# Decoder layer on one core: operands cleared earlier, expert weights split in the second pass, key copy and end of routing on GpSimd, a new order on every engine

## Chip, cores, metric

The kernel runs on one core of a Trainium2 chip. The metric is device time in microseconds (us), median of three runs. The engines are TensorE (PE, with its weight loads as PEld), VectorE (DVE), ScalarE (ACT), GpSimd (POOL) and SyncE (SP), whose queue issues all transfers here.

## What is computed

A decoder layer over x of 32 batches x 128 tokens x 256 channels and a context of the same shape, in float32, with 16 heads of 16 channels, and eight experts of which two count for each token:

```python
def _L0_attn_ref(X_embed, Wq, bq, Wk, bk, Wv, bv, Wo, bo):
    ...
    Q = X_embed @ Wq + bq
    K = X_embed @ Wk + bk
    V = X_embed @ Wv + bv
    ...                                 # reshape to 16 heads, scale Q and K by 1/16
    scores = jnp.einsum('neax,nebx->neab', Q, K)
    A = jax.nn.softmax(scores, axis=2)
    Out = jnp.einsum('neab,neax->neax', A, V)
    ...
def _L0_ffn_ref(hidden_states, router_w, expert_weights):
    ...
    probs = jax.nn.softmax(logits, axis=-1)
    topk_vals, topk_idx = jax.lax.top_k(probs, K_TOP)
    topk_w = topk_vals / (topk_vals.sum(-1, keepdims=True) + 1e-06)
    expert_out = jnp.einsum('nh,eho->eno', x, expert_weights)
    ...
    out = ((combined + remap_bias) * weights).sum(axis=0)
...
x = x + _L0_attn_ref(_layernorm(x, axis=-1), ...)
x = x + _L0_xattn_ref(_layernorm(x, axis=-1), ctx_1024, ctx_1024, ...)
x = x + _L0_ffn_ref(_layernorm(x, axis=-1), ...)
```

The first attention needs only the sum of each attention column, since A and V meet in the same token. The second one is a common softmax attention over the context, with a mask of a 64-token neighbourhood on either side.

## The kernel before

**Stages.** The 32 batches are 16 groups of two. Five stages work on a group: PROJECT (first norm, q1, k1, v1), SELF (first attention), CROSS (second attention), ROUTE (its output projection, the third norm, the router, half of the experts) and EXPERTS (the other half and the store). The program runs through 20 passes; in pass i stage s works on group i - s, so a full pass (4 to 15) works on five groups. Passes 5 to 15 are one hardware loop (`pipeline()`), the others are written out.

**Order.** Each engine has a list of calls at the end of its `iteration(i)`, the same list in every pass, and works through it in that order; semaphores tie the engines together. An engine whose next instruction waits does nothing else. `BANK_USERS` lists what uses the seven PSUM banks, in PE's order, and which bank each has; `freed_before()` makes PE wait for the reader of the bank's last user.

**Two parts of a number.** Each product has three terms of high and low parts: ACT rounds a value (`high...`, `split_high()`), DVE subtracts that from the value (`low...`, `split_low()`). Weights are split so in the first pass, those of the experts too (four pieces of 1024 columns): `split_later()` on ACT and on DVE.

**Heads.** `k_split` and `q_split` are laid out by head with six transfers each on SP's queue (`lay_k1()`, `lay_q1()` for the first attention, `lay_k2()`, `lay_q2()` for the second). Their targets are cleared once by GpSimd's `clear_operands()`, and SP waits for four of these clears before its first such transfer. The keys of the first attention go to `ks1_in`, and DVE's `lay_k1()` copies them in another order to `ks1`, 2048 elements a partition. PE's `self_scores(0)` waits for that copy (`k1_laid`) and for q.

**Units.** Both attentions have eight units of two heads. Self: `self_scores(u)` on PE, `self_max(u)` on DVE, `self_exps(u)` on ACT, `self_invert(u)` on DVE, `self_weights(u)` on PE; then `copy_w_row()` on DVE, `spread_w()` on SP, `weigh_v()` on GpSimd, and `turn_o1()` on PE. Cross: `cross_scores(u)`, `cross_max(u)` (four masked maxima), `cross_exps(u)`, `cross_turn(u)` on PE, `copy_turned(u)` on ACT for even units and DVE for odd ones, `cross_attend(u)` on PE.

**Routing.** DVE takes a chain of small steps from `route_total()` to `route_done()`, each behind a wait for the one before (`stepped(n)`): share, largest, its place, the same for the second, the weights `r_w`, the coefficients `r_c` and `r_bias`. ACT's `base()` then writes x2 plus `r_bias` to y, and `sum_first()` on DVE and `scale_second()` on ACT with `sum_second()` on GpSimd add the experts' outputs to it. A product of an expert is in two halves, `experts_half(h)`, of three matmuls of 512 columns.

**Norms.** DVE's statistics, GpSimd's `deviation1()` to `deviation3()`, DVE's `normalize1()` to `normalize3()`, PE's `turn_h...()`. GpSimd's `residual1()` and `residual2()` add biases; SP's `load_x()` waits for `residual1()`.

## Time and profile before

| | before |
|---|---|
| median of 3 runs | 776.54 us (774.23 to 776.77) |
| profiled execution, its own time | 776.02 us |
| its span | 774.2 us |
| mean granted clock of TensorE | 0.963 of full speed |
| PE busy | 684.5 us, 88% of the span |
| weight loads busy | 571.7 us, 74% |
| DVE busy | 639.4 us, 83% |
| ACT busy | 594.8 us, 77% |
| GpSimd busy | 209.6 us, 27% |

The median is of runs without a profile; the profiled execution's own time is compared with its span, the time from its first to its last instruction. Busy times are shares of the whole span; the passes at both ends work on fewer than five groups. In timelines L is a line of the kernel, then the operation, output<-input and count; a bracket gives the idle time ahead and what ended it.

### The profile page before, as it was taken

To read this page: it belongs to the slowest core of one execution; us is meant where nothing else is said; L and a number is where in the kernel's file an instruction comes from. 1 tells how busy PE (TensorE), PEld (TensorE's weight loads), DVE (VectorE), ACT (ScalarE), POOL (GpSimd) and SP (SyncE) were. 2 spreads that over 40 slices of the span, in tenths; PEclk is the share of its full clock that TensorE was granted. 3 is DMA by queue.
4 is the path that set the end of the run, shared out by engine and by line. 5 is a ranking of instruction groups with operands and counts; after the bars stand their busy time and mean duration, and the time that the engine had idled before them with its cause. 6 is when DMAs were issued, how large, how long until landed. Compare 5 with 4: busy or idle time off the path is not lost.

```text
span 774.2 us, 21156 instructions
## 1 busy us (share of the span) xinstructions
PE 684.5 (88%) x5954; PEld 571.7 (74%) x5954; DVE 639.4 (83%) x2519; ACT 594.8 (77%) x2610; POOL 209.6 (27%) x296
## 2 busy tenths in 40 slices
PE   3167788999999999999999999999999999989777
PEld 3156676888878787878878787878888787867565
DVE  3736898888888998988888999988888889876743
ACT  3554888787888889787878888897878888884722
POOL 4412020231414131321414140422314141313133
PEclk9667999999999999999999999999999999999888
DMA  6604343233342333223242433322232423312000
GB/s 181 186 14 126 102 114 107 65 84 97 83 124 81 109 96 96 73 81 96 63 122 81 119 85 109 82 82 81 76 101 82 123 81 109 83 30 79 19 1 27
DMA packets 79337, 68.68 MB, mean 89 GB/s; under 512 B 12984, under 2 KB 79296, under 8 KB 79296
## 3 DMA queue, kind: packets, MB, share of 16 engines
q1 hardware_dynamic: 79296, 68.20, 31.6%
q8 instruction: 18, 0.29, 0.2%
q14 instruction: 23, 0.19, 0.1%
HBM read 13.38 MB, written 4.19 MB: 23 GB/s over the span
## 4 chain that ended last, share of the span: by engine, by line
PE 57%; DVE 18%; issue 8%; ACT 7%; SPq 5%; DMA 3%; POOL 2%; DVEq 0%; ACTq 0%; POOLq 0%
PE bank L1430 24%; PE bank L1302 7%; DVE bank L885 7%; PE bank L1290 7%; PE bank L1375 4%; PE bank L1280 4%; PE bank L1331 4%; PE bank L1391 4%; DVE nmax L885 3%; ACT space L590 3%; SPq L365 2%; PE small L1349 2%; ACT space L664 1%; SPq L419 1%; DVE v L1072 1%
## 5 line engine op out<-in xcount | busy, mean ns | idle before, releaser
L590 ACT ACTIVATE space<-bank,nmax 128x128 f32<-128x128 f32 x1024 | 362.3, 413 | 17.1 <-PE small L1349 8.0
L590 ACT ACTIVATION_READ_ACCUMULATOR space<-bank,nmax 128x1 f32 x1024 | 259.2, 254 | 0.0
L1430 PE MATMUL bank<-w_experts,turned_h 128*128 128x512 f32 x768 | 211.0, 410 | 1.3 <-ACT r_exp L681 1.0
L1430 PEld LDWEIGHTS bank<-w_experts,turned_h 128*128 128x128 f32 x768 | 138.7, 193 | 31.5 <-issue 7.1
L885 DVE CUSTOM_DVE_ANT_0 bank<-bank,mask 128x128 f32<-128x128 f32 x512 | 132.0, 321 | 8.3 <-PE bank L1363 5.9
L516 POOL TENSOR_TENSOR space<-space 128x256 f32<-128x256 f32 x128 | 94.9, 742 | 56.5 <-ACT space L664 44.8
L1375 PE MATMUL bank<-ident,space 128*128 128x128 f32 x512 | 80.6, 281 | 13.3 <-ACT space L590 7.2
L832 DVE TENSOR_REDUCE nmax<-bank 128x4 f32<-128x512 f32 x128 | 86.0, 673 | 3.0 <-PE bank L1331 3.0
L1375 PEld LDWEIGHTS bank<-ident,space 128*128 128x128 f32 x512 | 59.6, 143 | 27.4 <-issue 12.5
L909 DVE SCALAR_TENSOR_TENSOR space<-bank,r_c,space 128x256 f32<-128x256 f32 x128 | 61.3, 479 | 22.0 <-ACT space L674 12.2
L664 ACT ACTIVATE space<-bank,r_c 128x256 f32<-128x256 f32 x128 | 54.4, 484 | 22.6 <-PE bank L1430 22.6
L885 DVE DVE_READ_ACCUMULATOR2_ANT nmax<- 128x1 f32 x512 | 71.4, 139 | 0.0
L1363 PE MATMUL bank<-ks,qs 128*128 128x256 f32 x256 | 56.8, 318 | 15.5 <-DVE q_split L806 13.6
L1290 PE MATMUL bank<-turned_in,w_k 128*128 128x256 f32 x384 | 59.4, 301 | 10.0 <-DVE w_v L791 5.6
L1331 PE MATMUL bank<-qs,ks 128*128 128x256 f32 x256 | 49.3, 321 | 19.0 <-DMA qs<-q_split 17.2
L473 POOL TENSOR_TENSOR x_o<-x_in,brow 128x512 f32<-128x512 f32 x16 | 20.6, 1284 | 156.4 <-DVE stats L813 148.5
L1290 PEld LDWEIGHTS bank<-turned_in,w_k 128*128 128x128 f32 x384 | 51.9, 201 | 13.1 <-DVE w_v L791 6.0
L1302 PE MATMUL bank<-w_o,turned_o 128*128 128x256 f32 x384 | 57.8, 294 | 4.1 <-DVE turned_o L1022 2.5
L468 POOL TENSOR_SCALAR rstd<-moments 128x2 f32<-128x2 f32 x48 | 10.5, 218 | 184.4 <-DVE moments L819 184.4
L537 POOL TENSOR_TENSOR o<-v,w_tok 128x512 f32<-128x512 f32 x16 | 16.9, 1059 | 155.0 <-DMA w_tok<-w_row 155.0
L1302 PE MATMUL bank<-w_v,turned_in 128*128 128x256 f32 x384 | 58.6, 289 | 0.0
L1363 PEld LDWEIGHTS bank<-ks,qs 128*128 128x128 f32 x256 | 38.4, 195 | 25.3 <-DVE q_split L806 16.4
(116 smaller groups left out, 1257.5 us busy)
## 6 DMA issues: line engine op xcount, KB each, us to landing
qs<-q_split SPq DMA_DIRECT2D x192, 128.0 KB, 2.5
ks_in<-k_split SPq DMA_DIRECT2D x96, 128.0 KB, 2.4
ks<-k_split SPq DMA_DIRECT2D x96, 128.0 KB, 2.4
x_in<-in_x SPq DMA_DIRECT2D x16, 256.0 KB, 2.7
c_in<-in_ctx SPq DMA_DIRECT2D x16, 256.0 KB, 3.0
out<-space SPq DMA_DIRECT2D x16, 256.0 KB, 2.2
space<-in_L_ffn_expert_weights SPq DMA_DIRECT2D x3, 512.0 KB, 6.8
w_tok<-w_row SPq DMA_DIRECT2D x64, 4.0 KB
```

The lines of the kernel that those rows point to most:

```text
L516: nc.gpsimd.tensor_tensor(y[:, 1, :], y[:, 1, :], scaled[:, e % 4, :], ALU.add)\
L590: last = nc.scalar.activation(e[:, u % SLOTS, hh, b, :], scores[:, col:col + P], ACT.Exp, bias=nmax[:, u, hh * PAIR + b:hh * PAIR + b + 1] ...
L664: nc.scalar.activation(scaled[:, e % 4, :], bank[:, bank_of(f"f{2 * q + 1}"), (e % 2) * D:(e % 2 + 1) * D], ACT.Copy, scale=r_c[:, 1, e:e ...
L832: nc.vector.tensor_reduce(nmax[:, u, :], scores.rearrange("p (s a) -> p s a", a=P), AX.X, ALU.max, negate=True).then_inc(maxed, 1)
L885: last = nc.vector.tensor_tensor_reduce(block, block, mask[:], 1.0, MASKED, ALU.add, ALU.min, nmax2[:, u, s:s + 1])
L909: nc.vector.scalar_tensor_tensor(out=y[:, 0, :], in0=bank[:, bank_of(f"f{2 * q}"), (e % 2) * D:(e % 2 + 1) * D], scalar=r_c[:, 0, e:e + 1] ...
L1290: last = nc.tensor.matmul(bank[:, bank_of(name), m * TOK2:(m + 1) * TOK2], weights[:, wp, c, m * P:(m + 1) * P], turned[:, xp, c, :], star ...
L1302: last = nc.tensor.matmul(bank[:, bank_of(name), b * D:(b + 1) * D], turned[:, xp, c, b * TOK:(b + 1) * TOK], weights[:, wp, b, c, :] if l ...
L1331: last = nc.tensor.matmul(bank[:, bank_of(f"s{u}"), hh * TOK2:(hh + 1) * TOK2], ks1[:, e, :], qs1[:, :, :, t:t + 8], start=True, stop=True)
L1363: last = nc.tensor.matmul(bank[:, bank_of(f"c{u}"), hh * TOK2:(hh + 1) * TOK2], qs2[:, e, :], ks2[:, :, e, :], start=True, stop=True)
L1375: last = nc.tensor.transpose(bank[:, bank_of(f"t{u}"), col:col + P], e2[:, u % SLOTS, hh, b, :], ident[:])
L1430: last = nc.tensor.matmul(bank[:, bank_of(f"f{f}"), :], turned_h3[:, xp, c, b * TOK:(b + 1) * TOK], WE[:, wp, c, col:col + 2 * D], start=( ...
```

## The change

- GpSimd: `clear_operands()` moves ahead of the sums; `clear_v2()` goes to the second pass, ahead of which `lay_k1()` and, new, `route_weights()`, `route_spread()`, `route_sum()` and `base()` stand. These are DVE's key copy, DVE's last routing steps and ACT's base.
- DVE: these steps go; two `tensor_tensor` become `scalar_tensor_tensor` with a factor of 1.0 (`route_key()`, `low_o2()`).
- The experts' weights are split by `split_experts()` in the second pass (SELF), on ACT at its end and on DVE ahead of `cross_max(7)`.
- ACT: `split_later()` stands ahead of `high_k1()` and `high_q1()`.
- SP: `load_context()` and `lay_k1()` move ahead of `store()`.
- PE, ACT, DVE: a new order, with new banks.

```diff
-    ("turn_ctx", CROSS, 2), ("s0", SELF, 4), ("s1", SELF, 5), ("s2", SELF, 0), ("s3", SELF, 6),
+    ("turn_ctx", CROSS, 3), ("s0", SELF, 2), ("s1", SELF, 6), ("turn_h2", CROSS, 4), ("f4", EXPERTS, 0),
...
-    ("logits", ROUTE, 2), ("k1", PROJECT, 3), ("c0", CROSS, 1), ("c1", CROSS, 0), ("q1", PROJECT, 4),
...
-    ("c6", CROSS, 5), ("t3", CROSS, 2), ("c7", CROSS, 6), ("t4", CROSS, 3), ("f0", ROUTE, 2), ("o1", SELF, 0),
...
+    ("logits", ROUTE, 1), ("c1", CROSS, 3), ("k1", PROJECT, 4), ("c2", CROSS, 6), ("c3", CROSS, 2),
...
+    ("t3", CROSS, 3), ("f0", ROUTE, 6), ("c7", CROSS, 3), ("t4", CROSS, 4), ("o1", SELF, 0), ("f1", ROUTE, 4),
...
                 lay_k2()
                 lay_q2()
+                load_context()
                 spread_w()
+                lay_k1()
                 store()
-                lay_k1()
-                load_context()
                 lay_q1()
                 load_x()
...
+                def lay_k1():
+
+                    if active(i, PROJECT):
+                        wait_alone(pool, laid["k1"], MOVES * 16 * (gp + 1))
+                        wait_alone(pool, self_scored, UNITS * gp)
+                        nc.gpsimd.tensor_copy(ks1[:].rearrange("r e (g t) -> r e g t", t=8),
+                                              ks1_in[:].rearrange("r g (e t) -> r e g t", t=8)).then_inc(k1_laid, 1)
+
+                def route_weights():
+
+                    if active(i, ROUTE):
+                        pool.wait_ge(r_step, 15 * (gr + 1))
+                        nc.gpsimd.tensor_tensor(r_w[:], r_top[:], r_rnorm[:].unsqueeze(2).to_broadcast([P, PAIR, 2]), ALU.mult)\
+                            .then_inc(r_tail, 1)
...
+                def route_sum():
+
+                    if active(i, ROUTE):
+                        wait_alone(pool, first_summed, EX * gr)
+                        wait_alone(pool, second_scaled, EX * gr)
+                        pool.wait_ge(r_tail, 4 * gr + 4)
+                        nc.gpsimd.tensor_tensor(r_c[:], r_wh[0][:], r_wh[1][:], ALU.add).then_inc(routed, 1)
+                        nc.gpsimd.tensor_tensor(r_bias[:], r_pw[:, :, 0], r_pw[:, :, 1], ALU.add).then_inc(bias_routed, 1)
+
+                def base():
+
+                    if active(i, ROUTE):
+                        wait_alone(pool, bias_routed, gr + 1)
+                        wait_alone(pool, stored, 16 * gr)
+                        for b in range(PAIR):
+                            last = nc.gpsimd.tensor_scalar(y[:, b, :], x2[:, b, :], r_bias[:, b:b + 1], None, ALU.add)
+                        last.then_inc(base_ready, 1)
...
                 deviation1()
                 deviation3()
+                clear_operands()
                 sum_second()
+                weigh_v()
                 residual2()
-                weigh_v()
+                lay_k1()
+                route_weights()
+                route_spread()
+                route_sum()
+                clear_v2()
+                base()
                 residual1()
                 deviation2()
-                clear_operands()
-                clear_v2()
...
+                def split_experts():
+
+                    if isinstance(i, int) and i == SELF:
                         act.wait_ge(experts_in, 2 * C * 16)
                         for k in range(2 * C):
                             nc.scalar.activation(e_half(0, k), e_raw[k], ACT.Copy).then_inc(w_high, 1)
...
-                STEPS = 18
+                STEPS = 15
...
-                        nc.vector.tensor_tensor(r_key[:], r_eq[:], falling[:], ALU.mult).then_inc(r_step, 1)
+                        nc.vector.scalar_tensor_tensor(out=r_key[:], in0=r_eq[:], scalar=1.0, in1=falling[:], op0=ALU.mult,
+                                                       op1=ALU.mult).then_inc(r_step, 1)
```

**GpSimd, a written-out full pass (pass 4)**, before, from the experts' sums (`space<-space`) on; `o<-v,w_tok` is `weigh_v()`, `x_o` a residual, `rstd` a deviation:

```order
L516 TENSOR_TENSOR space<-space 128x256 x8
L473 TENSOR_TENSOR x_o<-x,brow 128x512
L537 TENSOR_TENSOR o<-v,w_tok 128x512
L473 TENSOR_TENSOR x_o<-x_in,brow 128x512
L468 TENSOR_SCALAR rstd<-moments 128x2
L470 TENSOR_TENSOR rstd<-rstd,minus_half 128x2
```

The same place now:

```order
L579 TENSOR_TENSOR o<-v,w_tok 128x512
L473 TENSOR_TENSOR x_o<-x,brow 128x512
L536 COPY ks<-ks_in 128x2048
L543 TENSOR_TENSOR r_w<-r_top,r_rnorm 128x4
L550 TENSOR_TENSOR r_pw<-r_top,r_w 128x4
L552 TENSOR_TENSOR r_eq<-r_hot,r_w 128x16
L552 TENSOR_TENSOR r_wh<-r_hot,r_w 128x16
L561 TENSOR_TENSOR r_c<-r_eq,r_wh 128x16
L562 TENSOR_TENSOR r_bias<-r_pw 128x2
L570 TENSOR_SCALAR space<-x,r_bias 128x256 x2
L473 TENSOR_TENSOR x_o<-x_in,brow 128x512
```

The key copy, six small steps and the base stand between the two residuals.

**DVE, the end of the second round of routing in the same pass**, before (`L1141` is `add_x1()`, `L894` a `copy_turned()`):

```order
L956 TENSOR_TENSOR r_key<-r_eq,falling 128x16
L962 TENSOR_REDUCE r_first<-r_key 128x2
L1180 COPY ks<-ks_in 128x2048
L968 TENSOR_TENSOR r_hot<-falling,r_first 128x16
L981 SCALAR_TENSOR_TENSOR r_norm<-r_top 128x2
L988 RECIPROCAL r_rnorm<-r_norm 128x2
L1141 TENSOR_TENSOR x<-bank,x_o 128x512
L994 TENSOR_TENSOR r_w<-r_top,r_rnorm 128x4
L894 COPY space<-bank 128x512
```

And now (`L840` is `low_o1()`; the ISA rows between are `cross_max(6)`, one of its four maxima shown):

```order
L997 TENSOR_TENSOR r_eq<-r_rest,r_top 128x16
L840 TENSOR_TENSOR turned_o<-bank,turned_o 128x512
L1004 SCALAR_TENSOR_TENSOR r_key<-r_eq,falling 128x16
L1011 TENSOR_REDUCE r_first<-r_key 128x2
L1017 TENSOR_TENSOR r_hot<-falling,r_first 128x16
L1030 SCALAR_TENSOR_TENSOR r_norm<-r_top 128x2
L931 ISA bank,nmax<-bank,mask 128x128
L931 ISA nmax 128x1
```

The key copy is gone, and the last two `cross_max()` units stand behind `r_hot` instead of ahead of it.

**PE, the middle of that pass**, before (`L1290` with `w_q` is `project_q1()`, `L1349` the self weights, `L1363` cross scores, `L1375` cross turns, `L1302` with `w_v` is `project_v1()`):

```order
L1409 MATMUL bank<-router_t,turned_h 128x8 x12
L1290 MATMUL bank<-turned_in,w_k 128x256 x6
L1363 MATMUL bank<-ks,qs 128x256 x2
L1290 MATMUL bank<-turned_in,w_k 128x256 x6
L1363 MATMUL bank<-ks,qs 128x256 x2
L1290 MATMUL bank<-turned_in,w_q 128x256 x12
L1349 MATMUL small<-space,rsum 32x128 x12
L1363 MATMUL bank<-ks,qs 128x256 x4
L1302 MATMUL bank<-w_v,turned_in 128x256 x6
L1375 MATMUL bank<-ident,space 128x128 x4
L1363 MATMUL bank<-ks,qs 128x256 x4
```

And now:

```order
L1421 MATMUL bank<-router_t,turned_h 128x8 x12
L1375 MATMUL bank<-ks,qs 128x256 x2
L1302 MATMUL bank<-turned_in,w_k 128x256 x6
L1375 MATMUL bank<-ks,qs 128x256 x2
L1361 MATMUL small<-space,rsum 32x128 x8
L1302 MATMUL bank<-turned_in,w_k 128x256 x6
L1375 MATMUL bank<-ks,qs 128x256 x2
L1302 MATMUL bank<-turned_in,w_q 128x256 x12
L1387 MATMUL bank<-ident,space 128x128 x8
L1314 MATMUL bank<-w_v,turned_in 128x256 x6
L1375 MATMUL bank<-ks,qs 128x256 x2
L1314 MATMUL bank<-w_v,turned_in 128x256 x6
```

The last self weights stand before k1's second half, not behind q1, and the first two cross turns stand together behind q1.

## Rows read from the trace of the kernel before

**Rows 1.** Stretches (ends, length, busy PE, PEld, DVE, ACT, POOL, clock, DMA, GB/s): two full passes.

```profile
145.20:188.07 42.87, 41.19 (x374) 34.78 (x374) 38.87 (x157) 36.27 (x162) 12.26 (x17) 1.00 0.34 94
...
618.38:661.36 42.98, 41.21 (x374) 34.76 (x374) 38.74 (x157) 36.27 (x162) 12.26 (x17) 1.00 0.31 86
```

**Rows 2.** Timeline of PE in one pass (start, us, what [idle before it]).

```profile
384.09 0.63 PE L1375 MATMUL bank<-ident,space 128*128 128x128 f32 x4 [0.29 <-ACT space L590]
...
385.92 0.50 PE L1363 MATMUL bank<-ks,qs 128*128 128x256 f32 x2 [0.97 <-DVE q_split L806]
...
390.08 0.63 PE L1375 MATMUL bank<-ident,space 128*128 128x128 f32 x4 [0.52 <-DVE v L842]
```

**Rows 3.** Timeline of DVE in the same pass.

```profile
387.50 0.78 DVE L968 TENSOR_TENSOR r_hot<-falling,r_first 128x16 f32<-128x16 f32 x1
...
392.08 0.28 DVE L885 CUSTOM_DVE_ANT_0 bank<-bank,mask 128x128 f32<-128x128 f32 x1
...
393.04 0.14 DVE L885 DVE_READ_ACCUMULATOR2_ANT nmax<- 128x1 f32 x1
...
393.62 1.23 DVE L1180 CAST ks<-ks_in 128x2048 fp32r<-128x2048 f32 x1
394.76 0.17 DVE L968 TENSOR_TENSOR r_hot<-falling,r_first 128x16 f32<-128x16 f32 x1
```

**Rows 4.** Timeline of GpSimd in the same pass.

```profile
387.20 1.06 POOL L537 TENSOR_TENSOR o<-v,w_tok 128x512 f32<-128x512 f32 x1 [8.20 <-DMA w_tok<-w_row]
```

**Rows 5.** SP's queue in the same pass: start and time of issuing.

```profile
383.29 2.68 SPq L419 DMA_DIRECT2D w_tok<-w_row  x4
...
387.11 3.84 SPq L365 DMA_DIRECT2D ks_in<-k_split  x6
```

**Rows 6.** The page, part 6: the key transfers: count, KB, us to landing.

```profile
ks_in<-k_split SPq DMA_DIRECT2D x96, 128.0 KB, 2.4
```

**Rows 7.** The page, part 5: GpSimd's additions of 256 and 512 elements.

```profile
L516 POOL TENSOR_TENSOR space<-space 128x256 f32<-128x256 f32 x128 | 94.9, 742 | 56.5 <-ACT space L664 44.8
...
L473 POOL TENSOR_TENSOR x_o<-x_in,brow 128x512 f32<-128x512 f32 x16 | 20.6, 1284 | 156.4 <-DVE stats L813 148.5
```

**Rows 8.** Timeline of GpSimd in the first pass.

```profile
15.04 1.80 POOL L529 MEMSET ks_in<- 128x2048 f32 x1
...
31.33 0.95 POOL L523 MEMSET v<- 128x1024 f32 x1 [4.92 <-DVE w_experts L867]
```

**Rows 9.** Timeline of ACT in the first pass.

```profile
16.58 0.84 ACT L581 ACTIVATE k_split<-bank,bcol 128x256 fp32r<-128x256 f32 x2 [6.67 <-PE bank L1290]
...
19.46 0.63 ACT L563 ACTIVATE w_o<-space 128x512 fp32r<-128x512 f32 x1 [0.53 <-DMA x_o<-in_L_xattn_Wv]
...
23.20 0.62 ACT L563 ACTIVATE w_o<-x 128x512 fp32r<-128x512 f32 x1
```

**Rows 10.** SP's queue in the first pass.

```profile
25.61 3.82 SPq L365 DMA_DIRECT2D ks_in<-k_split  x6
```

**Rows 11.** Timeline of DVE, end of first and of second pass.

```profile
30.05 1.22 DVE L867 TENSOR_TENSOR w_experts<-v,w_experts 128x1024 fp32r<-128x1024 f32 x1
31.31 2.05 DVE L1180 CAST ks<-ks_in 128x2048 fp32r<-128x2048 f32 x1
...
52.40 0.29 DVE L1111 COPY w_row<-small 128x128 f32<-128x128 f32 x1 [0.98 <-PE small L1349]
```

**Rows 12.** Timeline of PE: second pass begins; third pass's `turn_h2()`.

```profile
35.23 2.07 PE L1331 MATMUL bank<-qs,ks 128*128 128x256 f32 x8 [15.26 <-DMA qs<-q_split]
...
68.17 1.12 PE L1280 MATMUL bank<-ident,h 128*128 128x128 f32 x4 [0.58 <-DVE h L826]
```

**Rows 13.** Timeline of PE in the last pass but one.

```profile
742.12 1.80 PE L1302 MATMUL bank<-w_o,turned_o 128*128 128x256 f32 x12 [2.52 <-DVE turned_o L1022]
743.72 7.25 PE L1430 MATMUL bank<-w_experts,turned_h 128*128 128x512 f32 x24
...
755.79 13.64 PE L1430 MATMUL bank<-w_experts,turned_h 128*128 128x512 f32 x48 [1.00 <-ACT r_exp L681]
```

More of the change, by code:

```diff
@@ L529, in clear_operands, with route_spread @@
                             nc.gpsimd.memset(s, 0.0).then_inc(zeros_ready, 1)
+                def lay_k1():
[9 more added lines that the diff above has]
+                            .then_inc(r_tail, 1)
+                def route_spread():
+                    if active(i, ROUTE):
+                        pool.wait_ge(r_tail, 4 * gr + 1)
+                        nc.gpsimd.tensor_tensor(r_pw[:], r_top[:], r_w[:], ALU.mult).then_inc(r_tail, 1)
+                        for j in range(2):
+                            nc.gpsimd.tensor_tensor(r_wh[j][:], r_hot[j][:], r_w[:, :, j:j + 1].to_broadcast([P, PAIR, EX]), ALU.mult)\
+                                .then_inc(r_tail, 1)
+                def route_sum():
[6 more added lines that the diff above has]
+                def base():
+                    if active(i, ROUTE):
+                        wait_alone(pool, bias_routed, gr + 1)
[3 more added lines that the diff above has]
+                        last.then_inc(base_ready, 1)
                 def weigh_v():
@@ L607, in split_later @@
                         split_high(names[FIRST_WEIGHTS:])
+                def split_experts():
+                    if isinstance(i, int) and i == SELF:
                         act.wait_ge(experts_in, 2 * C * 16)
@@ L666, in scale_second @@
                                              scale=r_c[:, 1, e:e + 1]).then_inc(second_scaled, 1)
-                def base():
-                    if active(i, ROUTE):
-                        act.wait_ge(routed, gr + 1)
-                        wait(act, stored, 16 * gr)
-                        for b in range(PAIR):
-                            last = nc.scalar.activation(y[:, b, :], x2[:, b, :], ACT.Identity, bias=r_bias[:, b:b + 1])
-                        last.then_inc(base_ready, 1)
                 def router_exps():
@@ L767, in iteration @@
                 copy_turned(2)
+                high_o1()
                 cross_exps(4)
-                high_o1()
                 cross_exps(5)
+                copy_turned(4)
                 cross_exps(6)
                 cross_exps(7)
-                copy_turned(4)
-                base()
+                scale_second(0)
+                copy_turned(6)
                 spread_r()
-                copy_turned(6)
-                scale_second(0)
+                copy_r()
                 scale_second(1)
-                copy_r()
+                split_experts()
             pipeline(act, iteration)
@@ L861, in split_later, with split_experts @@
                             .then_inc(router_ready, 1)
+                def split_experts():
+                    if isinstance(i, int) and i == SELF:
                         dve.wait_ge(falling_ready, EX)
@@ L942, in route_top @@
                         stepped(2 + 6 * j)
+                        if j == 0:
+                            wait(dve, routed, gr)
                         nc.vector.tensor_reduce(r_top[:, :, j], (r_p, r_rest)[j][:], AX.X, ALU.max).then_inc(r_step, 1)
@@ L1204, in iteration @@
                 normalize3()
-                normalize1()
+                sum_first(3)
+                self_invert(3)
+                self_invert(4)
+                add_v2()
+                scale_biases()
                 self_max(6)
-                self_invert(3)
-                sum_first(3)
-                self_invert(4)
+                self_invert(5)
+                low_h3()
                 self_max(7)
-                low_h3()
                 low_h1()
-                add_v2()
-                router_max()
-                route_total()
-                self_invert(5)
-                split_first()
                 cross_max(0)
                 self_invert(6)
+                router_max()
+                split_first()
+                self_invert(7)
+                cross_max(1)
+                route_total()
                 route_share()
-                self_invert(7)
+                copy_w_row()
                 route_top(0)
-                cross_max(1)
+                cross_max(2)
                 route_equal(0)
+                cross_max(3)
+                route_key(0)
                 low_k1()
-                route_key(0)
-                copy_w_row()
-                cross_max(2)
-                cross_max(3)
+                copy_turned(1)
+                route_place(0)
                 low_q1()
                 cross_max(4)
-                route_place(0)
-                copy_turned(1)
+                split_later()
+                add_v1()
                 route_hot(0)
@@ L1551, in iteration @@
                 cross_scores(4)
-                cross_scores(5)
-                cross_turn(1)
                 project_v1(1)
                 cross_attend(0)
+                cross_attend(1)
                 cross_turn(2)
+                cross_scores(5)
                 turn_o1()
                 cross_scores(6)
-                turn_router()
-                cross_attend(1)
                 cross_turn(3)
+                experts_half(0)
+                experts_half(1)
                 cross_attend(2)
+                cross_attend(3)
```

152 lines of the change are left out of this document (60 added, 92 removed).

## Prediction

> **What bounds the kernel now.** I read the busy time by stretches first. From 145 to 661 us stand twelve full passes of 43.0 us, the first and last of them in [rows 1]: the clock is 1.00 (the 2.4 GHz level), PE is busy 41.2 of 43.0 us, DVE 38.8, ACT 36.3, GpSimd 12.3. So PE is the bound, and has about 1.8 us of waits. The timeline names all of them: 0.29 for an exponential, 0.97 for DVE's low part of q, 0.52 for DVE's bias of v [rows 2], together 1.78. That is the most that better order can give in a pass, unless PE's own work shrinks, which it does not: the matmuls are the same in number and shape. DVE is nearly as full, and it works in program order, so what matters about the moves to GpSimd is whether DVE, which PE waited for twice, gets its time back.
>
> The next view is DVE against GpSimd. A small `r_hot` product, 0.17 us in one place, took 0.78 us in another [rows 3], and it ended at 388.28, when the `weigh_v()` product on GpSimd (387.20 to 388.26) did [rows 4]. DVE's `TENSOR_TENSOR` with both inputs in SBUF stood still until GpSimd's operation was over. The trace has a second case: DVE's CAST of the keys took 2.05 us at 31.31 where it takes 1.23 elsewhere, beside a GpSimd memset of 0.95 [rows 3, 8, 11].
>
> **The change, part by part.** Times inside a pass are on the clock of the pass shown, which starts at 359.6.
>
> *PE's order, full passes.* The same products; I follow the new order with the spacings of the old one. The three waits go: the scores of unit 5 had q1's bank and waited for `low_q1()`, and now have another; unit 3's turn has v1's bank still, but `add_v1()` now comes before `cross_max(5)` and not after it; and units 0 and 1 are turned when their exponentials, now ahead of `high_k1()`, are over. Floor 41.1 us for a pass: busy 41.2, give or take 0.2 for other neighbours. Saved: 1.9 at most.
>
> *DVE's work.* It loses the key copy, 1.14 us from its start to the next start [rows 3], and seven small steps of routing (0.17 each as `r_hot` in [rows 3], half of it overlapped), some 1.9 in all. ACT loses two activations. Both only loosen engines that are not the bound.
>
> *The key copy on GpSimd.* No row shows a one-input copy of 2048 elements there. Below: the memset of the same size, 1.80 us [rows 8]; it writes but reads nothing. Above: GpSimd's additions of two inputs, 742 ns for 256 elements and 1284 for 512 [rows 7], so 2.1 ns an element, 4.5 us for 2048. The copy has one stream in and one out, nearest to the memset; I take d = 2.2 us. When does it start? The weights of units 5 to 7, which stood behind all of `project_q1()`, now stand before the second half of k1, so `w_row` and SP's four issues of it come 1.8 earlier than 383.29, at 381.5; they take 2.7, the six key transfers 3.8 [rows 5], the store no longer between them, and the last of them, begun at 387.4, lands 2.4 later [rows 6]. The copy starts near 390.0 (SP's own order leaves 0.2). And DVE? The second `route_hot()` was at 394.76; the key copy (1.14) and two maxima units of 0.96 each (392.08 to 393.04) no longer stand ahead of it [rows 3], and some 0.8 of PE's waits are gone: 390.9. So it falls inside the copy, and by the row of 387.50 DVE stands until 390.0 + d = 392.2, 1.3 us. Queued behind it are the last two maxima, `add_x1()` and `copy_turned(5)`; ACT's exponentials 6 and 7 wait for the maxima, PE's `cross_attend(5)` for the copy. By my count `copy_turned(5)` would be ready 0.5 before PE needs it, so PE stands 0.8. A pass: 41.1 + 0.8 = 41.9, against 43.0 a gain of 1.1, **twelve times: 13.2**.
>
> The Trainium skill says the same of the mechanism ("SBUF — State Buffer", Who interferes with whom): a DVE instruction with two SBUF inputs contends with a GpSimd instruction that reads SBUF, and the second one fully blocks; [rows 3, 4] agree. It speaks against moving elementwise work to GpSimd next to such steps. On the price of the copy its page "GPSIMD Engine Reference", 3.1, gives 1.03 cycles an element for a simple body and 1.8 for its best general loop at 1.2 GHz; as estimates 1.8 and 3.1 us for 2048. By the first a pass would be about 41.5 and the kernel near 750, by the second 42.8 and near 766.
>
> *End of routing and base on GpSimd.* Six steps at 0.2 to 0.3 (the line through [rows 7] begins at 0.2) and two additions of a scalar to 256 elements at about 0.5, between the 0.4 of the memset's rate and the 0.74 of two inputs, all of them behind DVE's last maxima: the base is ready some 4.8 after the copy's end, near 397.0, and `sum_first(0)` comes on DVE at about 396.9. Hidden; uncovered it costs its lateness one for one.
>
> *Start.* The clears began at 15.04 [rows 8], behind an addition that waits for a bias; they now stand ahead of it, some 9 us earlier. But ACT now takes all later weights before k1's high part: k1 was written at 16.58, those weights run from 19.46 to 23.82 [rows 9], so k1 is out at 24.6. SP began the key transfers at 25.61, when the zeros were there [rows 10]; now 24.7. So one gate takes the place of another, and the first scores (35.23 [rows 12]) come 0.9 earlier, not 9: the experts' split that left this stretch was in its shadow. The key copy on GpSimd must end by 34.3: 30.5 + 2.2 does. x of the next group is loaded later, behind GpSimd's copy and addition; DVE's statistics then stand ahead of a maximum for about as long as ACT is still busy.
>
> *Second pass.* Weights 6 and 7 stand before half of k1 and all of q1, so `w_row` (52.40 [rows 11]) comes 4 us sooner, the start's 0.9 among them. Behind it the expert split now stands on DVE before `add_x1()`: four of 1.22 [rows 11], 4.9, of which some 3 lie beside PE's output projection (12 matmuls took 1.6 in [rows 13], at the lower clock level nearly twice that). 4 - 4.9 + 3 = 2.1, and 0.3 for a clearing of v on GpSimd ahead of the deviation: **1.8** at the third pass's `turn_h2()`, 68.17 [rows 12].
>
> *Other partly full passes* (2, 3, 16, 17): the same order with slack elsewhere, 1.0 each, **4**.
>
> *Last but one pass.* Six expert products now stand before the output projection, where PE stood 2.52, so 18 and not 24 follow it (24 took 7.1, 743.72 to 750.8 [rows 13]): 1.8 sooner for `turn_h3()`, of which I keep 1.5. And f0 no longer has the bank of the logits, which cost 1.00 [rows 13]. GpSimd's longer end of routing is covered by the 13.6 us of expert products. **2.5**.
>
> **Sum:** 13.2 + 1.8 + 4 + 2.5 = 21.5 us. The profiled execution took 776.02 with a span of 774.2, so about 754.5; the median, 776.54, stands 0.5 above it: **755**.
>
> **Rivals.**
> - *No lock in the way* (20 in 100): the keys land a microsecond later, or DVE comes sooner, and the second `route_hot()` slips in ahead; or a one-input copy does not block. For it: 0.9 us is all that separates them, and my count of 15 instructions can be off by that. A pass is 41.1 to 41.2: 12 x 1.85 = 22, with the ends 8.3: 746.
> - *The ends alone gain* (15): d near 3, or a new wait of about 1 us in a pass that I did not see, such as `high_k1()` behind two exponentials. A pass is 42.7 to 42.9: 2 + 8 = 10: 767.
> - *The slow copy* (13): d = 4.5. DVE stands 3.6, PE 3.1, a pass is 44.2: 14 slower, the start loses its 0.9 and 2 more at the statistics, other ends keep 5: about 785 to 788. It decides from d = 3.3, where the stall equals the three waits that went. Against it: there is one input, not two.
> - My forecast, 52.
>
> **Numbers.** A measurement here tells about 0.3%, 2.3 us, from no change. The forecast's own bounds are d from 1.8 to 2.7, 750 to 762. The range takes in the rivals at 746 and 767 with some slack: 743 to 771. Faster: 20 + 52 and most of 15, less what is cut off near zero, 0.83; same 0.04; slower 0.13.
>
> **What the new profile would show.** A full pass of 41.9 with PE's busy time at 41.1; one wait of PE near the pass's end, released by DVE's copy of unit 5; GpSimd's copy of the keys at about 2.2 us and the second `r_hot` at over 1 us, ending with it; the three waits of [rows 2] gone. First scores at 34.3, the key transfers from 24.7; the wait of 1.00 before the last 48 expert products gone. I am wrong if the copy takes over 3 us, if `r_hot` is 0.17 beside it, or if PE's busy time in a pass is over 41.5.

## The result, and the profile after

The changed kernel took **753.76 us** (median of four runs, 751.88 to 755.42) beside 776.0 for the kernel before on the same chip: ratio 0.9716, 95% interval 0.9684 to 0.9748. The forecast was 755. The profiled execution took 754.81 with a span of 753.0. Its page, engine by engine (busy time, share of the span, instructions):

```profile
span 753.0 us, 21180 instructions
...
PE 677.4 (90%) x5954; PEld 571.7 (76%) x5954; DVE 634.8 (84%) x2391; ACT 588.8 (78%) x2578; POOL 291.0 (39%) x440
```

Where a pass begins is read from the timeline of PE: the four transposes of `turn_h2()`, right behind those of the context. With these starts the two spans divide like this (us):

| stretch | before | after | gained | forecast |
|---|---|---|---|---|
| start and first two passes, to the third pass's `turn_h2()` | 68.17 | 69.36 | -1.2 | 1.8 |
| passes 2 and 3 | 77.93 | 73.71 | 4.2 | 2 |
| passes 4 to 15 | 516.18 | 499.15 | 17.0 | 13.2 |
| from pass 16 to the end | 111.92 | 110.78 | 1.1 | 4.5 |
| span | 774.2 | 753.0 | 21.2 | 21.5 |

The total fits far better than its terms, and that is luck: two of them were too high by 3 each, and two too low by 4 and 2.

Two full passes by stretches (ends, length, then busy PE, PEld, DVE, ACT, POOL, clock, DMA, GB/s; against [rows 1]):

```profile
350.21:391.95 41.74, 40.92 (x374) 34.73 (x373) 38.26 (x149) 36.01 (x161) 17.22 (x26) 1.00 0.34 95
143.07:183.95 40.88, 40.56 (x374) 34.72 (x372) 36.58 (x148) 36.02 (x161) 17.19 (x26) 1.00 0.36 98
```

There are two kinds. The first two full passes took 40.88 and 40.85, the ten behind them 41.74 on average ((642.22 - 224.80) / 10). The timeline shows what tells them apart. Of the slow kind, GpSimd, DVE and PE:

```profile
380.35 1.90 POOL L536 CAST ks<-ks_in 128x2048 fp32r<-128x2048 f32 x1 [2.65 <-DMA ks_in<-k_split]
...
385.21 1.86 POOL L570 TENSOR_SCALAR space<-x,r_bias 128x256 f32<-128x256 f32 x2 [0.46 <-POOL r_bias L562]
```

```profile
380.38 0.17 DVE L1011 TENSOR_REDUCE r_first<-r_key 128x2 f32<-128x16 f32 x1
380.58 1.70 DVE L1017 TENSOR_TENSOR r_hot<-falling,r_first 128x16 f32<-128x16 f32 x1
...
387.18 1.00 DVE L955 SCALAR_TENSOR_TENSOR space<-bank,r_c,space 128x256 f32<-128x256 f32 x2 [0.49 <-POOL space L570]
```

```profile
427.34 0.42 PE L1403 MATMUL bank<-space,v 128*32 128x128 f32 x8 [0.84 <-DVE space L940]
```

The copy starts 0.23 before the second `r_hot` and runs to 382.25; so does `r_hot`, which takes 1.70 in place of 0.17. The PE row is that of the pass behind, one pass later at the same place (0.79 in this one): the only wait of PE over 0.2 us in such a pass, for DVE's copy of unit 5. The base on GpSimd ends at 387.07, and DVE stands 0.49 for it ahead of `sum_first(0)`; no wait of PE follows. Now the fast kind:

```profile
173.34 0.17 DVE L1017 TENSOR_TENSOR r_hot<-falling,r_first 128x16 f32<-128x16 f32 x1
...
175.49 0.69 DVE L1164 TENSOR_TENSOR x<-bank,x_o 128x512 f32<-128x512 f32 x1
```

```profile
174.78 1.90 POOL L536 CAST ks<-ks_in 128x2048 fp32r<-128x2048 f32 x1 [4.33 <-DMA ks_in<-k_split]
```

Here the keys landed later, `r_hot` was through 1.3 us ahead of the copy, and nobody stood. The second DVE row ran beside the copy: a `TENSOR_TENSOR` too, but with one input in PSUM (`bank`), and it took its usual 0.69. So **0.2 us of order between two engines decides 0.87 us of a pass.** The three waits of [rows 2] are gone from both kinds.

The start went otherwise than forecast. GpSimd, DVE, and then PE and SP:

```profile
6.10 1.80 POOL L529 MEMSET ks_in<- 128x2048 f32 x1
6.19 10.65 DVE L868 TENSOR_SCALAR h<-x_in,moments,rstd 128x256 f32<-128x256 f32 x2 [1.27 <-POOL rstd L470]
...
7.84 5.25 POOL L529 MEMSET qs<- 128x4096 f32 x2
...
13.04 3.65 POOL L529 MEMSET ks<- 128x4096 f32 x1
16.64 1.10 POOL L529 MEMSET rsum<- 128x1040 f32 x1
...
22.16 2.93 PE L1302 MATMUL bank<-turned_in,w_k 128*128 128x256 f32 x12 [4.09 <-DVE w_v L833]
...
31.97 2.92 POOL L536 CAST ks<-ks_in 128x2048 fp32r<-128x2048 f32 x1 [14.23 <-DMA ks_in<-k_split]
...
35.76 2.50 PE L1343 MATMUL bank<-qs,ks 128*128 128x256 f32 x10 [7.18 <-DMA qs<-q_split]
```

```profile
26.13 3.83 SPq L365 DMA_DIRECT2D ks_in<-k_split  x6
```

The clears now begin at 6.10, 0.09 before DVE's first normalization, and DVE gets through its two instructions only at 16.84: 10.65 us for what takes 0.74 elsewhere. k's first projection comes at 22.16 (13.55 before), the key transfers at 26.13 ([rows 10]: 25.61), the first scores at 35.76 ([rows 12]: 35.23). Moving the clears 9 us ahead made the start later. The first key copy shows the other side of the lock: three of DVE's weight splits ran from 31.25 to 33.14, and GpSimd's copy took 2.92 where it takes 1.90.

### The profile page after: what moved, and what is told of

It reads as the page before. It is cut to its first block, busy times and chain, and to the rows that moved or that the text cites. A ratio compares the mean times of both kernels' runs of the same rounds, so it can differ in the third digit from the quotient of the medians.

```text
span 753.0 us, 21180 instructions
## 1 busy us (share of the span) xinstructions
PE 677.4 (90%) x5954; PEld 571.7 (76%) x5954; DVE 634.8 (84%) x2391; ACT 588.8 (78%) x2578; POOL 291.0 (39%) x440
## 4 chain that ended last, share of the span: by engine, by line
PE 61%; DVE 15%; issue 8%; SPq 5%; DMA 3%; ACT 3%; POOL 3%; DVEq 0%; POOLq 0%; ACTq 0%
PE bank L1442 18%; PE bank L1302 9%; PE bank L1314 7%; PE bank L1387 5%; PE bank L1292 4%; SPq L365 4%; PE bank L1343 4%; PE bank L1375 4%; PE small L1361 4%; PE bank L1403 3%; DVE bank L931 3%; PE bank L1421 3%; ACT space L637 2%; DVE h L868 2%; DVE nmax L931 2%
## 5 line engine op out<-in xcount | busy, mean ns | idle before, releaser
L637 ACT ACTIVATE space<-bank,nmax 128x128 f32<-128x128 f32 x1024 | 367.4, 431 | 42.8 <-DVE nmax L931 18.2
L637 ACT ACTIVATION_READ_ACCUMULATOR space<-bank,nmax 128x1 f32 x1024 | 264.5, 270 | 0.0
L1442 PE MATMUL bank<-w_experts,turned_h 128*128 128x512 f32 x768 | 213.9, 409 | 1.2 <-ACT space L701 0.7
L1442 PEld LDWEIGHTS bank<-w_experts,turned_h 128*128 128x128 f32 x768 | 135.4, 191 | 23.8 <-ACT space L701 0.9
L1343 PE MATMUL bank<-qs,ks 128*128 128x256 f32 x256 | 60.0, 333 | 9.7 <-DMA qs<-q_split 8.9
L1375 PE MATMUL bank<-ks,qs 128*128 128x256 f32 x256 | 61.7, 328 | 3.9 <-DMA qs<-q_split 3.5
L1302 PE MATMUL bank<-turned_in,w_k 128*128 128x256 f32 x384 | 57.5, 295 | 5.7 <-DVE w_v L833 4.1
L1302 PEld LDWEIGHTS bank<-turned_in,w_k 128*128 128x128 f32 x384 | 51.9, 197 | 11.2 <-DVE w_v L833 4.5
L536 POOL CAST ks<-ks_in 128x2048 fp32r<-128x2048 f32 x16 | 32.2, 2010 | 62.0 <-DMA ks_in<-k_split 62.0
L1314 PE MATMUL bank<-w_o,turned_o 128*128 128x256 f32 x384 | 53.8, 290 | 2.2 <-DVE turned_o L840 1.5
L1403 PE MATMUL bank<-space,v 128*32 128x128 f32 x1024 | 44.6, 284 | 10.1 <-DVE space L940 9.3
```

The costliest lines, as they stand in the source:

```text
L637: last = nc.scalar.activation(e[:, u % SLOTS, hh, b, :], scores[:, col:col + P], ACT.Exp, bias=nmax[:, u, hh * PAIR + b:hh * PAIR + b + 1] ...
L1302: last = nc.tensor.matmul(bank[:, bank_of(name), m * TOK2:(m + 1) * TOK2], weights[:, wp, c, m * P:(m + 1) * P], turned[:, xp, c, :], star ...
L1314: last = nc.tensor.matmul(bank[:, bank_of(name), b * D:(b + 1) * D], turned[:, xp, c, b * TOK:(b + 1) * TOK], weights[:, wp, b, c, :] if l ...
L1343: last = nc.tensor.matmul(bank[:, bank_of(f"s{u}"), hh * TOK2:(hh + 1) * TOK2], ks1[:, e, :], qs1[:, :, :, t:t + 8], start=True, stop=True)
L1375: last = nc.tensor.matmul(bank[:, bank_of(f"c{u}"), hh * TOK2:(hh + 1) * TOK2], qs2[:, e, :], ks2[:, :, e, :], start=True, stop=True)
L1403: last = nc.tensor.matmul(attended[tile:tile + 2 * HD, col:col + P], v2_by_head[:, b, e, :], e2_t[:, u % 2, hh, b, :], start=(u % 2 == 0), ...
```

## The experiments

The theory, from these traces: a full pass is PE's own 40.6 to 40.9 us plus what `r_hot` makes DVE and PE stand, and the clears cost the start. (The letters in the expectations below are each run's own.) The rivals were that the 0.87 us come from elsewhere, that only one form of DVE's instruction is held, and on the cause of the whole gain: the order, or the moved work. All edits are against the changed kernel where nothing else is said; times are medians, ratios against the kernel before on the same chip.

### hot_stt: another form of the same step

```diff
-nc.vector.tensor_tensor(r_hot[j][:], falling[:], wide(r_first[:], EX), ALU.is_equal)
+nc.vector.scalar_tensor_tensor(out=r_hot[j][:], in0=falling[:], scalar=1.0, in1=wide(r_first[:], EX),
+                               op0=ALU.mult, op1=ALU.is_equal)
```

> Only the form of the two one-hot comparisons (r_hot) on DVE changes, from tensor_tensor to scalar_tensor_tensor with a factor of 1.0; the values are the same. In the changed kernel the second r_hot took 1.70 us instead of 0.17 in 10 of 12 full passes, because GpSimd's key copy had started 0.1 to 0.2 us before it; those passes take 41.74 us, the two in which the copy came later 40.87. Theory A, the lock takes only DVE's TENSOR_TENSOR form with two SBUF inputs: r_hot 0.17 beside the copy, all twelve passes near 40.9, the kernel 10 x 0.87 = 8.7 us shorter, near 745 (ratio to the kernel before 0.960). Theory B, the lock takes any DVE instruction with two SBUF inputs: r_hot still ends with the copy, 753.8, ratio 0.971. Theory C, the 0.87 us come from something else than the stretched r_hot: r_hot 0.17 but passes still 41.7.

752.05 us, ratio 0.9699 (0.9658 to 0.9740), full passes 41.7 as before. The timeline, GpSimd and DVE:

```profile
380.61 1.90 POOL L536 CAST ks<-ks_in 128x2048 fp32r<-128x2048 f32 x1 [2.70 <-DMA ks_in<-k_split]
380.80 1.74 DVE L1017 SCALAR_TENSOR_TENSOR r_hot<-falling,r_first 128x16 f32<-128x16 f32 x1
```

The form makes no difference: theory A of this run falls, and B holds. That it takes both inputs in SBUF is what the row at 175.49 above shows, with one input in PSUM and no delay.

### hold_copy: the copy waits for the step

```diff
                         wait_alone(pool, self_scored, UNITS * gp)
+                        if active(i, ROUTE):
+                            wait_alone(pool, r_step, 15 * gr + 13)
```

> GpSimd waits for the second r_hot of the same pass (the thirteenth routing step) before it starts the key copy; nothing else changes. Theory A and B (the stretched r_hot costs the pass 0.87 us): the copy starts at 30.6 us of the pass instead of 30.1, r_hot takes 0.17, passes 40.9, the kernel near 745 to 746 (ratio 0.961). Theory C (something else makes the pass 41.7, or the later copy and what stands behind it on GpSimd, the base and the sums, is what matters): no gain or a loss, 754 to 757.

**742.27 us**, ratio 0.9576 (0.9528 to 0.9623); the twelve full passes took 40.62 on average. A full pass by stretches, and its DVE and GpSimd rows:

```profile
347.51:388.15 40.64, 40.62 (x374) 34.84 (x373) 36.79 (x149) 35.96 (x161) 17.16 (x26) 1.00 0.35 97
```

```profile
377.81 0.18 DVE L1019 TENSOR_TENSOR r_hot<-falling,r_first 128x16 f32<-128x16 f32 x1
378.16 1.90 POOL L538 CAST ks<-ks_in 128x2048 fp32r<-128x2048 f32 x1 [3.23 <-DVE r_norm L1032]
```

A wait added to GpSimd saves 11.5 us, where 8 to 9 were expected. PE is busy for the whole pass, so this is the floor of this order: the stretched `r_hot` cost 41.74 - 40.62 = 1.1 us in each of ten passes, 0.79 to 0.84 of it the wait of PE. The rest is in PE's busy time (40.92 before, 40.62 here) and is not taken apart.

### clears_later and clears_act: the start

```diff
                     if isinstance(i, int) and i == PROJECT:
+                        pool.wait_ge(bcol_ready, 4)
                         for s in (ks1_in[:].bitcast(F32), qs1[:].bitcast(F32), ...):
```

> GpSimd's clearing of the operands at the start waits for DVE's scaled bias (four small instructions behind the first normalization), so it starts near 10.2 us and not at 6.1. Theory of the start: the back-to-back memsets hold DVE's TENSOR_SCALAR forms, which made the first normalization 10.65 us long and the first k projection 8.6 us late (22.16 against 13.55). Then here: normalization about 0.6 us, first transposes at 6.9, k projection at 13.6, but k1's high part stays behind ACT's later weights, so k1 is out at about 24.6, key transfers from 24.7 instead of 26.1 and first scores 1.4 us earlier; the kernel about 1.5 us shorter, 752. Rival: the zeros, now done near 22, or the transfers set the first scores, and nothing moves (753.8). Second rival: the later weights' low parts collide with the memsets and the start is up to 2 us later.

749.25 us, ratio 0.9655 (0.9615 to 0.9695). DVE and GpSimd at the start, then SP and PE:

```profile
5.84 0.74 DVE L869 TENSOR_SCALAR h<-x_in,moments,rstd 128x256 f32<-128x256 f32 x2 [1.26 <-POOL rstd L470]
...
9.83 1.80 POOL L530 MEMSET ks_in<- 128x2048 f32 x1 [4.02 <-DVE bcol L1126]
```

```profile
10.41 1.10 DVE L834 SCALAR_TENSOR_TENSOR w_q<-space,w_q 128x256 fp32r<-128x256 f32 x2
```

```profile
24.31 3.82 SPq L365 DMA_DIRECT2D ks_in<-k_split  x6
```

```profile
33.97 2.50 PE L1344 MATMUL bank<-qs,ks 128*128 128x256 f32 x10 [14.24 <-DMA qs<-q_split]
```

The first normalization takes 0.74 again. The transfers start at 24.31 and the scores at 33.97; the prediction had 24.7 and 34.3, so its chain was right but for the lock. The weight splits beside the memsets are not held (1.10 for two where they took 1.08 without): the same form that a reading instruction of GpSimd holds in hot_stt. The third pass begins 2.2 us sooner; the rest of the 4.5 stands in later passes, which differ by that much from one execution to the next (below).

clears_act also puts ACT's rounding of the later weights back behind k1 and q1:

```diff
-                split_later()
                 high_k1()
                 high_q1()
+                split_later()
```

> As clears_later (GpSimd's clears behind DVE's scaled bias), and ACT rounds the later weights behind the high parts of k1 and q1 again, not ahead of them. Theory of the start (two edits each cost it: the early clears by the lock, the later weights by ACT's order): k1 is out at about 18 us, the zeros at about 20.5, so the key transfers begin near 20.8 and not at 24.3, first scores near 30.5 instead of 33.97 in clears_later and 35.76 in the changed kernel; of these 3.4 us the third pass keeps 1 to 3, since the experts' split and the second pass's weights stand behind it: 746 to 748.5 against 749.25. Rival: the second pass waits for the later weights or the context anyway, and nothing moves: 749.

749.75 us, ratio 0.9669 (0.9639 to 0.9699). The transfers began at 20.51 and the first scores at 31.83, and the third pass at 65.63 (67.14 in clears_later); but that pass took 37.36 where it had taken 35.51, and nothing was left. The third pass by stretches, clears_later and then clears_act:

```profile
67.14:102.65 35.51, 29.70 (x296) 24.54 (x297) 27.95 (x116) 30.71 (x146) 7.30 (x8) 0.94 0.40 109
65.63:102.99 37.36, 31.44 (x297) 26.49 (x297) 28.07 (x116) 30.99 (x146) 7.31 (x8) 0.88 0.38 104
```

The time is the rival's, but its reason is not seen: PE is not busy for 5.8 us in one and 5.9 in the other, so no new wait took the gain. PE's busy time grew by 1.7, at a mean granted clock of 0.88 in place of 0.94. One execution of each can't say whether the earlier start brings the lower clock.

### slow_copy: the rival with a slow copy, tried

```diff
-nc.gpsimd.tensor_copy(ks1..., ks1_in...)
+nc.gpsimd.tensor_tensor(ks1..., keys, keys, ALU.add)
```

This kernel doubles the keys of the first attention, so its output is another one; the instructions behind are the same.

> GpSimd's key copy is replaced by an addition of the keys to themselves, the same 2048 elements with two inputs, so that it takes longer (the keys are doubled: the first attention is of other scores, the work after it the same). By the rows of 256 and 512 elements I expect 4.5 us. Lock theory: the second r_hot ends with it and takes some 4.3 us in the passes where it comes behind the start of the copy; a full pass takes 41.74 + 2.6 = 44.3, the kernel about 780 to 788. Rival (the copy's length is hidden, only its start matters): near 755 to 760.

792.7 us, ratio 1.0228 (1.0192 to 1.0263): **slower than the kernel before, by about 2%**. The timeline, GpSimd, DVE and PE, and the stretches behind PE's wait, then two passes (from one turn of the context to the next):

```profile
442.99 3.60 POOL L537 TENSOR_TENSOR ks<-ks_in 128x2048 fp32r<-128x2048 f32 x1 [2.70 <-DMA ks_in<-k_split]
443.18 3.45 DVE L1017 TENSOR_TENSOR r_hot<-falling,r_first 128x16 f32<-128x16 f32 x1
```

```profile
449.93 0.66 PE L1403 MATMUL bank<-space,v 128*32 128x128 f32 x8 [2.56 <-DVE space L940]
```

```profile
447.00:449.90 2.90, 0.36 (x9) 0.09 (x8) 2.90 (x18) 2.16 (x13) 1.47 (x7) 0.92 0.01 3
449.90:452.00 2.10, 2.07 (x14) 1.59 (x15) 1.46 (x4) 1.81 (x8) 2.10 (x3) 0.50 0.00 0
452.00:454.00 2.00, 2.00 (x11) 1.56 (x10) 1.23 (x4) 0.78 (x2) 1.58 (x3) 0.79 0.01 4
454.00:456.00 2.00, 2.00 (x19) 1.42 (x21) 1.72 (x5) 0.65 (x2) 0.00 (x0) 1.00 0.37 128
...
411.72:456.47 44.75, 42.16 (x377) 35.64 (x373) 40.20 (x148) 36.03 (x161) 18.90 (x26) 0.96 0.32 88
456.47:499.83 43.36, 40.84 (x374) 34.69 (x373) 39.94 (x148) 35.84 (x161) 18.89 (x26) 1.00 0.33 91
```

The addition took 3.60, not 4.5, and still cost more than I had for 4.5. The wait of 2.56 is the old 0.84 and the 1.7 of longer copy. What I had not priced is behind it: PE's granted clock falls to 0.50, its 1.2 GHz level, and is back at 1.00 from 453.0 on (0.66 over 452.5 to 453.0). That pass took 44.75, with PE busy 42.16; the next kept its clock behind nearly the same wait (2.51) and took 43.36, which is 41.7 and the 1.7 of copy. The clock's fall is 1.4 on top, in eight of the ten passes.

### key_on_dve, tail_on_dve, order_alone, moves_alone: which part gave the gain

The edits are shortened to the calls that move. key_on_dve puts the key copy back on DVE, ahead of the second `route_hot()`:

```diff
                 route_place(1)
+                lay_k1()        # nc.vector.tensor_copy
                 route_hot(1)
```

> The key copy stands on DVE again, where it stood relative to the routing steps (ahead of the second r_hot); routing's end and the base stay on GpSimd and PE's order stays the new one. Theory A (moving the copy gave nothing as long as r_hot runs into it): DVE is held 1.14 us by its own copy instead of 1.5 by the lock, so the pass is 41.4 to 41.7 and the kernel 750 to 754. Rival (DVE's freed time is what gave the gain): DVE has 1.1 us more work in each pass and sets the pace, 42.3 to 42.9 a pass, 761 to 768.

754.53 us, ratio 0.9723 (0.9682 to 0.9765): the same as the changed kernel. Ten full passes took 41.24, better than 41.74, but the first two were 41.57 and 41.93, and the third pass began at 71.65 (69.36). As it stood in the change, the moved copy was worth nothing; held back, as in hold_copy, it is worth 12 us (742.27).

order_alone leaves only the new order (with its start and experts' split):

```diff
+                route_weights() ... route_spread() ... route_sum() ... route_done()   # on DVE, from add_x1() on
                 cross_exps(7)
+                base()                                                               # on ACT
                 scale_second(0)
```

> The new order of the instructions on all engines with none of the moved work: the key copy on DVE (ahead of the second r_hot), the last steps of routing on DVE and the base on ACT, as in the kernel before; start and experts' split as in the changed kernel. Theory (the gain is PE's order, DVE's freed time is worth little): a full pass 41.2 to 41.6, where key_on_dve had 41.24, the kernel 754 to 759. Rival (taking work off DVE is what lets the new order run): the 0.8 us of small steps stand ahead of the copy of unit 5 and of the base, a pass is 42 to 43, the kernel 762 to 775.

778.24 us, ratio 1.0043 (1.0022 to 1.0063). **My theory that the order is the gain falls**: all of it is lost, with full passes of 42.9. PE, ACT and DVE:

```profile
400.67 0.65 PE L1390 MATMUL bank<-ident,space 128*128 128x128 f32 x4 [1.37 <-ACT space L668]
```

```profile
398.99 0.91 ACT L678 ACTIVATE space<-x,r_bias 128x256 f32<-128x256 f32 x2 [0.75 <-DVE r_key L1027]
399.80 0.82 ACT L668 ACTIVATE space<-bank,r_c 128x256 f32<-128x256 f32 x2
```

```profile
396.18 0.68 DVE L1154 TENSOR_TENSOR x<-bank,x_o 128x512 f32<-128x512 f32 x1
...
398.72 0.15 DVE L1027 COPY r_key<-r_c 128x2 f32<-128x2 f32 x1
```

The banks say why. In the new table t7 takes over bank 4 from f1. So `cross_turn(7)` waits until ACT has scaled f1, the second batch's products of experts 0 and 1, with r_c (`scale_second(0)`), and r_c is one of routing's last results. On DVE routing ends at 398.87, between copies and statistics; then ACT makes the base, then the scaling. tail_on_dve takes the base out of this chain (on GpSimd again) and leaves the rest:

> From order_alone one thing goes back to the changed kernel: the base is on GpSimd; the key copy and the last steps of routing stay on DVE. In order_alone a pass took 42.9 us against 41.24 with both on GpSimd, and PE stood 1.37 us before unit 6 or 7 was turned, whose bank waits for ACT to scale an expert's product, which stood behind routing's end and the base on ACT. Theory A (both parts cost, since both stand ahead of that scaling): routing ends as late as in order_alone, 398.7 in its pass of 405.55, but ACT scales at once, 0.8 sooner, so PE waits about 0.5: a pass of 42.0 to 42.2, the kernel 763 to 768. Theory B (the base on ACT is all of it): 41.3, the kernel 755. Theory C (the late end of routing is all of it): 42.9, 778.

772.18 us, ratio 0.9938 (0.9913 to 0.9962); passes of 42.45. All waits of PE over 0.2 in such a pass:

```profile
400.02 0.42 PE L1406 MATMUL bank<-space,v 128*32 128x128 f32 x8 [0.42 <-DVE space L903]
402.28 0.66 PE L1390 MATMUL bank<-ident,space 128*128 128x128 f32 x4 [0.54 <-ACT space L678]
406.34 0.66 PE L1295 MATMUL bank<-ident,c_in 128*128 128x128 f32 x4 [0.29 <-DVE space L918]
```

So of the 1.7 us between key_on_dve (41.24) and order_alone (42.9), the end of routing on DVE costs 1.2 and the base on ACT 0.45. I had 42.0 to 42.2 and 763 to 768: both parts cost, the routing steps more than I gave them. Of their 1.2, t7's bank is 0.54; the other two waits come to 0.71, where key_on_dve has a single one of 0.36, and PE's busy time is 0.3 longer (41.18 for 40.92).

moves_alone is the other half, the kernel before with the key copy, the end of routing and the base on GpSimd and with its old order and banks (in the first pass the copy stands behind the clears, not shown):

```diff
                 residual2()
                 weigh_v()
+                lay_k1()
+                route_weights()
+                route_spread()
+                route_sum()
+                base()
```

> The other half: the order of the kernel before on all engines, with the key copy, the last steps of routing and the base moved to GpSimd, at the places that they have there in the changed kernel. Theory A (order and moves need each other: the three waits of PE, 0.29, 0.97 and 0.52, come from the old order and stay, and DVE's freed time comes behind them): a pass of 42.7 to 43.1, the kernel 771 to 777. Theory B (the moves alone bring the gain): 41.5 to 42, the kernel 755 to 762. Theory C (the key copy's lock adds to the old waits): 43.5 to 44.5, 782 to 795.

775.08 us, ratio 0.9994 (0.9971 to 1.0018). Full passes of 43.04, with the waits of [rows 2] where they were:

```profile
426.73 0.63 PE L1374 MATMUL bank<-ident,space 128*128 128x128 f32 x4 [0.29 <-ACT space L640]
428.56 0.50 PE L1362 MATMUL bank<-ks,qs 128*128 128x256 f32 x2 [0.96 <-DVE q_split L846]
...
432.73 0.63 PE L1374 MATMUL bank<-ident,space 128*128 128x128 f32 x4 [0.52 <-DVE v L882]
```

The order alone gives nothing, the moves alone give nothing, both give 22 us.

### all_three and hold_clears: the edits together

> The key copy held until the second r_hot is done, the clears behind the scaled bias, the later weights behind k1 and q1 on ACT. If the gains add: 742.3 (copy held) less 4.5 (clears) less 1 to 3 (ACT's order): 735 to 738, ratio 0.948 to 0.951. If the start's gains are lost where the passes are bound by PE anyway, 740 to 742.

> The key copy held until the second r_hot is done and the clears behind the scaled bias, with ACT's order left as in the changed kernel. The gains of hold_copy (11.5 us) and clears_later (4.5 us) should add to 737.8, as with ACT's order put back (738.65); if ACT's order was worth something there, 739 to 741.

all_three (copy held, clears later, ACT's order back) took **738.65 us**, ratio 0.9529 (0.9502 to 0.9556); hold_clears, without ACT's edit, 740.89, ratio 0.9561 (0.9531 to 0.9592). The two intervals overlap, so ACT's edit is not told apart, and they are 15 and 13 us better than the change as made. Both medians stand above what the single gains add to (735 to 738 and 737.8). Of the 4.5 us of clears_later, 1.4 to 3.6 came on top of hold_copy by the medians; hold_copy's interval (0.9528 to 0.9623) covers both ratios, so this rest is not told from nothing.

## Why the prediction was right, and where not

**The lock (right).** The forecast had the copy at 30.4 of the pass, `r_hot` inside it and held to its end, DVE standing 1.3, PE 0.8 before `cross_attend(5)`. Measured: the copy at 30.14 (380.35 - 350.21), DVE 1.53, PE 0.79 to 0.84. The term d = 2.2 measured 1.90. The second `r_hot` was counted at 31.3 of the pass and came at 30.37, so the stall fits in part by luck: the copy was 0.3 shorter and began 0.3 sooner, and `r_hot` ran into it 0.9 sooner. Of the 0.9 us that the count left to the rival without a lock, 0.2 were real; the first two full passes show that rival, and hold_copy what it is worth.

**PE's floor (size off).** I took 41.1 of PE's busy 41.2; hold_copy has 40.62 for the same 374 products at the same clock of 1.00. So "busy" in [rows 1] was not all work; that it held some 0.5 us of small gaps, which a better order closed, is my reading, and no run shows the gaps by themselves. Floor 0.5 lower, stall 1.1 rather than 0.8, and two passes out of the lock make 17.0 and not 13.2.

**"Both only loosen engines that are not the bound" (wrong).** I priced the seven routing steps and the base at nothing beyond the lock, and put all of the 1.9 on PE's order. tail_on_dve against key_on_dve says that the routing steps on DVE cost 1.2 us a pass in this order, and moves_alone says that taking them off is worth nothing in the old one. The sum did not suffer, since both were in the change; the reason given did. The step that failed is that I followed the banks of the three old waits and not those of t7 and f1, which bring a new wait as soon as r_c is late (1.37 us in order_alone, 0.54 in tail_on_dve).

**Start and second pass (wrong: -1.2, not 1.8).** The sentence "the clears begin some 9 us earlier" stood without a look at what DVE does at 6.2. clears_later shows that lock to be the cause at the start. In the second pass there is another of the same kind: three of DVE's low parts of the experts took 5.19 us from 58.35, where four at 1.22 were counted, beside GpSimd's key copy from 59.79, which itself took 2.67. That one I did not take apart.

**Passes 2 and 3 (4.2, not 2).** The 1.0 for each was flat, without a row. Nearly all of the gain is pass 3: 37.66 where it took 41.56, at a clock of 1.00 in both, with PE's busy time 35.29 for 36.95 and waits like the first two of [rows 2] gone there too.

**The ends (1.1, not 4.5).** The wait of 1.00 for the exponentials is gone, and `turn_h3()` came 6.6 us behind the output projection where it came 8.7. But 1.2 of these 2.0 are given back at the router, in the last pass's ACT rows:

```profile
730.47 0.47 ACT L715 ACTIVATE space<-bank,r_c 128x256 f32<-128x256 f32 x1 [0.33 <-POOL space L516]
730.84 0.59 ACT L619 ACTIVATE turned_h<-bank 128x512 fp32r<-128x512 f32 x1
```

The turned rows were there at 729.56, and ACT took them at 730.84, behind four scalings that wait one by one for GpSimd's sums. The rest is partly the clock: pass 16 took 40.74 here at a mean clock of 0.92, and 39.15 in hot_stt at 0.96, with the same order. A term of 1 us for a pass like that can't be judged from one execution.

**The slow copy (right in sign, mis-sized).** It was to decide from d = 3.3. On the line from 753.8 at 1.90 to 792.7 at 3.60, an estimate, 776 is met at 2.9, because a long stand costs PE's clock as well.

**What stays open.** Why the keys landed 3.9 and 3.2 us after the end of their last issue in the first two full passes and 2.2 later. From the first key issue to the copy the trace has three and two packets of instruction fetches in those passes and none in the pass at 350.21; no run changes that. Nor does a run take back the two `scalar_tensor_tensor` with a factor of 1.0 by themselves.

## What to carry to other kernels

Work moved to GpSimd is not free for DVE: look at what DVE runs at that very moment, and if a short step with two SBUF inputs lands just behind the start of a long GpSimd instruction, make GpSimd wait; here its copy began 0.5 us later in the pass (30.65 for 30.14), and that saved 11.5 us in all. Price an order and the moves that come with it together: each of the two alone was worth nothing. And for each buffer that an order hands on, name the last reader and the chain behind it, not only for the waits that one means to remove.

## What the runs showed of the hardware

- DVE's instruction with two SBUF inputs is held to the end of GpSimd's copy or addition in either form (1.70, 1.74 and 3.45 us for 0.17), but not by memsets: 1.10 beside one, 1.08 without. With one input in PSUM it is not held by the copy either (0.69). The Trainium skill, "SBUF — State Buffer", Who interferes with whom, makes this distinction between a GpSimd instruction that reads SBUF and one that only writes; these runs agree.
- A normalization by `TENSOR_SCALAR` is held by memsets: 10.65 us for two, 0.74 with the memsets later. The same section of the Trainium skill has the lock last for an instruction; here the first of the two took 7.05 us, past the ends of three memsets in a row, and the second 3.67. Memsets that followed one another closely on GpSimd kept DVE out.
- It goes both ways: GpSimd's copy took 2.92 and 2.67 beside DVE's runs, 1.90 alone.
- A one-input copy of 128 x 2048 took 1.90 us, an addition of as many 3.60, which the rows of 256 and 512 elements had put at 4.5. The base took 0.93 for 256 elements, where I had 0.5.
- With a stand of PE of 2.50 to 2.67 us the granted clock fell for some 3 us (to 0.50) in eight of ten passes, and in two it did not; behind the stands of 0.8 in the changed kernel it stayed at 1.00.
